# A conditioned, quantised feed-forward block on one core: the condition product as four 32x32 quadrants, without a block diagonal

## The chip, the cores and the metric

The kernel runs on one core of a Trainium2 chip. The metric is the device time of one execution in microseconds; three runs of the kernel before are shown. A core has five engines that run at the same time, each through its own list of instructions in order: TensorE (matmuls, transposes), VectorE, ScalarE, GpSimd (POOL in the rows) and SyncE (SP), whose queue issues the plain transfers. They wait for each other through semaphores only.

## The reference, cut to what matters

`x` is (32 batches, 32 channels, 256 features) in float32. Each batch has a token that picks one of 200 matrices of 32 x 32.

```
xc = einsum('bct,bcd->bdt', x, weights[tok])          # condition: one 32x32 matrix per batch
def linear_bit(x, w, g):
    n  = g * x * rsqrt(mean(x*x, -1) + 1e-8)
    s  = 127 / max(max|n|, 1e-4);  xq = clip(round(n*s), -128, 127) / s
    m  = mean|w|;                  wq = round(tanh(w/(m+1e-8))) * arctanh(m)
    return xq @ wq.T
h   = silu(linear_bit(xc, w1, g1)) * linear_bit(xc, w2, g2)   # 1024 wide
out = x + linear_bit(h, w3, g3)
```

## The kernel before, in words

The 1024 rows (32 batches of 32 channels) are eight tiles of 128 partitions, four batches to a tile; two tiles are a pair. The steps, with the functions that write them:

- **Index and gather.** SP loads the tokens as a 4 x 8 table. VectorE casts them, TensorE multiplies them with `group32` (4 x 128, built by GpSimd) so that each partition holds the first row of its batch's matrix, VectorE adds the channel (`row_idx`), and GpSimd issues eight indirect transfers, `gather(t)` (L238), one a tile, that bring each partition its row of 32 values (`cw_rows`). A pair's two gathers count on one semaphore.
- **Condition.** `diagonal(p)` on VectorE (L489) spreads a pair's rows over a block-diagonal 128 x 128 matrix for each tile; `condition(p)` on TensorE (L742) does one full matmul per tile in float32, which the chip runs as two passes. Both tiles of a pair lie in one PSUM bank: pairs 0 and 1 in the two banks of `a_ps`, pairs 2 and 3 in `y_ps`.
- **Weights.** For each of three weights, halves are summed in magnitude (`abs_sum_half`: ScalarE, and VectorE for two halves), `total(m)` on TensorE (L731) adds over the partitions, `mean(m)` on VectorE (L499) makes the scale, `tanh(m)` on ScalarE rounds to integers, `w_turn(m, h)` transposes on TensorE, and `keep_w(m, h)` copies to SBUF.
- **x.** `x_squares(p)` (ScalarE), `x_roots(p)` (GpSimd), `x_gains(p)` (VectorE, L533: the products with g1 and g2), `x_peak_of(p)`, `x_scales(p)` (VectorE), `x_round(p)` (GpSimd for g1, ScalarE for g2), `x_turn(p)` (TensorE), `x_keep(p)` (VectorE).
- **Hidden, for each tile t.** `up_a(t)`, `up_v(t)` (TensorE, into `a_ps` and `v_ps`, which are not doubled: `up_a(t+1)` waits for `silu(t)`, `up_v(t+1)` for `hidden(t)`), `silu(t)` (ScalarE), `hidden(t)` (VectorE), `squares(t)` (ScalarE), `gain(t)` and `h_roots(t)` (GpSimd), `peak_of`, `step_of`, `scale_of` (VectorE), `rounding(t)` (ScalarE). `turn(t)` on SP transposes by a transfer for the first six tiles; the last two go by TensorE (`h_turn`, `keep_h`). `down(t)` (TensorE), `residual(t)` (VectorE), `store(t)` (SP).
- **Small steps.** `logarithm()` and `arctanh()` make the factor of the weights, with two table loads on ScalarE; `deq_of(t)` makes the scale of the output.

What sets the order is written out by hand: each engine's block ends in a list of calls, and an engine does nothing else while it waits for the next call's semaphore. Two places matter for the change: `mean(0)` is called behind `diagonal(0)` on VectorE, and `w_turn(0, 0)` behind `condition(0)` on TensorE.

Of the kernel before, what the change touches and what calls it, by code (L numbers as in the profile page):

```python
# [8 lines left out]
INT32 = mybir.dt.int32  # L9
UINT32 = mybir.dt.uint32  # L10
ALU = mybir.AluOpType
# [3 lines left out]
P = 128  # L15
# [24 lines left out]
def adaln_ffn(nc, x, cond, cond_w, w1, g1, w2, g2, w3, g3, out):  # L40
    ctx = ExitStack()
    with ctx:
# [16 lines left out]
        cond_i = sb("cond_i", [PER_TILE, TILES], INT32)  # L59
# [7 lines left out]
        group32 = sb("group32", [PER_TILE, P])  # L67
        blocks = sb("blocks", [P, PER_TILE, CHAN])
# [6 lines left out]
        cond_f = sb("cond_f", [PER_TILE, TILES])  # L75
        row_idx = sb("row_idx", [P, TILES], INT32)
        cw_rows = sb("cw_rows", [P, TILES, CHAN])
        cw_diag = sb("cw_diag", [P, TILES, P])
# [44 lines left out]
        xc_ps = [bank.rearrange("p (t f) -> p t f", t=2) for bank in (a_ps[:, 0:HALF], a_ps[:, HALF:], y_ps[0][:, :], y_ps[1][:, :])]  # L123
        xt_ps = [y_ps[0][:, :].bitcast(FP16), y_ps[1][:, :].bitcast(FP16), t_ps[0][:, :], t_ps[1][:, :]]
        idx_ps = v_ps[:, 16:16 + TILES]
# [7 lines left out]
        cw_in = [sem(f"cw_in{p}") for p in range(PAIRS)]  # L133
        ht_in = [sem(f"ht{i}_in") for i in range(TURNED)]

        group_made, part_made, ones_made, ident_made = sem("group_made"), sem("part_made"), sem("ones_made"), sem("ident_made")
        blocks_made, roots_made, lift_made = sem("blocks_made"), sem("roots_made"), sem("lift_made")
        cond_cast, chan_made, idx_summed, idx_ready, diag_ready = sem("cond_cast"), sem("chan_made"), sem("idx_summed"), sem("idx_ready"), sem("diag_ready")
# [25 lines left out]
        def _(sp):  # L164
# [17 lines left out]
            sp.dma_start(cond_i[:], cond.rearrange("(t b) -> b t", b=PER_TILE), allow_slow_non_contiguous=True).then_inc(cond_in, 16)  # L182
# [22 lines left out]
            turn(3)  # L205
            store(0)
            store(1)
            turn(4)
# [10 lines left out]
        def _(pool):  # L219

            pool.memset(group32[:], float(CHAN)).then_inc(group_made, 1)
            pool.wait_ge(group_made, 1)
            pool.affine_select(out=group32[:], in_=group32[:], compare_op=ALU.is_ge, fill=0.0, base=0,
                               pattern=[[1, P]], channel_multiplier=-CHAN).then_inc(group_made, 1)
            pool.wait_ge(group_made, 2)
            pool.affine_select(out=group32[:], in_=group32[:], compare_op=ALU.is_ge, fill=0.0, base=CHAN - 1,
                               pattern=[[-1, P]], channel_multiplier=CHAN).then_inc(group_made, 1)
            pool.iota(part_i[:], [[0, 1]], base=0, channel_multiplier=1).then_inc(part_made, 1)
            pool.memset(ones[:], 1.0).then_inc(ones_made, 1)
            pool.memset(blocks[:], 1.0).then_inc(blocks_made, 1)  # L230
# [683 lines left out]
```

## Time and profile before

| | us |
|---|---|
| three runs | 71.31, 71.49, 71.95 (median 71.49) |
| span of the profiled execution | 68.9 |
| around the span, against the median | 2.6 |
| VectorE busy | 52.7 (76%), 107 instructions |
| ScalarE busy | 47.0 (68%), 72 |
| GpSimd busy | 46.5 (68%), 78 |
| TensorE matmuls busy | 44.3 (64%), 270 |

The profiled execution has no time of its own beside its span; what lies around the span (launch and end) is taken as the distance to the median of the three runs. The profile gives the busy time of each engine, a row of 40 slices with the busy share in tenths, a chain of waits followed back from the last instruction, and groups of instructions by line. Times in the rows count from the span's start.

### The profile page before, as it was taken

The numbers are of one execution on the slowest core, as the hardware profiler recorded it, in microseconds if no ns is written. First come the engines' busy times: TensorE is split into PE (matmuls) and PEld (weight loads), VectorE is DVE, ScalarE is ACT, GpSimd is POOL, SyncE is SP. The second block draws the span as 40 slices with busy tenths as digits, with TensorE's granted clock in tenths as the row PEclk, the third lists the DMA queues.
The fourth block names the chain that finished last, engine by engine and source line by source line (L and its number), as shares of the span: only waits on it lengthen the run. The fifth ranks groups of instructions, "written<-read, shape, count | busy, mean of one in ns | idle before, by whom it ended". The sixth has DMA issues, their size and how long they took to land.

```text
span 68.9 us, 978 instructions
## 1 busy us (share of the span) xinstructions
PE 44.3 (64%) x270; PEld 26.8 (39%) x270; DVE 52.7 (76%) x107; ACT 47.0 (68%) x72; POOL 46.5 (68%) x78
## 2 busy tenths in 40 slices
PE   0300230989466999669646967989999520998940
PEld 0200220657356885123514352243635400656620
DVE  0200602739899879999999999999999999998830
ACT  5206150879999999889996798999994897060000
POOL 5677688675276675789988769999698399800000
PEclk9999999999996589999999999999999999559999
DMA  0499999999100000000000007434272096902222
GB/s 0 85 369 363 351 297 326 421 366 342 47 0 0 0 0 0 10 0 5 0 5 0 0 0 152 93 65 97 55 141 88 27 131 120 261 4 76 75 77 76
DMA packets 11705, 7.79 MB, mean 113 GB/s; under 512 B 6836, under 2 KB 11316, under 8 KB 11700
## 3 DMA queue, kind: packets, MB, share of 16 engines
q1 hardware_dynamic: 11444, 7.60, 39.1%
q0 software_dynamic: 256, 0.13, 0.7%
q8 instruction: 2, 0.03, 0.2%
q14 instruction: 3, 0.02, 0.1%
HBM read 5.11 MB, written 1.05 MB: 89 GB/s over the span
## 4 chain that ended last, share of the span: by engine, by line
DVE 31%; PE 19%; DMA 16%; issue 13%; ACT 11%; POOL 4%; DVEq 0%; POOLq 0%
DMA cw_rows<-in_L_cond_weights,row_idx 9%; DVE hid L573 8%; PE y_ps L847 8%; ACT w_int L376 6%; DVE h_peak L582 5%; DMA hr_t<-hr 5%; PE t_ps L767 4%; DVE xg L539 3%; DVE x_peak L544 3%; ACT abs_values L371 3%; DVE w_t L526 3%; PE y_ps L790 2%; DMA cond_i<-in_itok_B 2%; POOL h_root L313 2%; PE y_ps L747 2%
## 5 line engine op out<-in xcount | busy, mean ns | idle before, releaser
L322 POOL TENSOR_TENSOR hg<-hid,g_all 128x1024 f32<-128x1024 f32 x7 | 16.5, 2364 | 2.5 <-ACT hr L427 1.8
L427 ACT ACTIVATE hr<-hg,h_scale 128x1024 int16<-128x1024 f32 x7 | 8.0, 1147 | 4.1 <-DVE h_scale L596 4.1
L573 DVE SCALAR_TENSOR_TENSOR hid<-v_ps,x_deq,gate 128x1024 f32<-128x1024 f32 x8 | 10.2, 1278 | 0.0
L242 POOL DMA_INDIRECT cw_rows<-in_L_cond_weights,row_idx x8 | 7.9, 984 | 3.0 <-issue 2.2
L847 PE MATMUL y_ps<-w_t,hr_t 128*128 128x256 f16 x64 | 9.8, 305 | 0.0
L582 DVE TENSOR_REDUCE h_peak<-hg 128x1 f32<-128x1024 f32 x8 | 9.6, 1204 | 0.0
L798 PE MATMUL a_ps<-w_t,xq_t 128*128 128x512 bf16 x32 | 8.2, 380 | 1.6 <-DVE xq_t L562 0.9
L798 PE MATMUL v_ps<-w_t,xq_t 128*128 128x512 bf16 x32 | 8.3, 381 | 1.1 <-DVE hid L573 0.9
L411 ACT ACTIVATE gate<-a_ps,x_deq 128x1024 f32<-128x1024 f32 x8 | 8.8, 1106 | 0.1
L419 ACT ACTIVATE h_sq_junk<-hid 128x1024 bf16<-128x1024 f32 x8 | 8.4, 1045 | 0.6 <-DVE hid L573 0.6
L376 ACT ACTIVATE w_int<-w_sb,inv_mean 128x2048 int16<-128x2048 f32 x3 | 6.0, 1995 | 2.8 <-DVE inv_mean L504 2.8
L371 ACT ACTIVATE abs_values<-w_sb 128x1024 bf16<-128x1024 f32 x4 | 4.2, 1054 | 5.1 <-DMA w_sb<-in_L_ffn_w 5.1
L847 PEld LDWEIGHTS y_ps<-w_t,hr_t 128*128 128x128 f16 x64 | 6.3, 108 | 2.2 <-issue 0.2
L737 PE MATMUL v_ps<-abs_sum,ones 128*128 128x1 f32 x12 | 2.4, 300 | 6.5 <-DVE abs_sum L486 5.0
L313 POOL TENSOR_TENSOR h_root<-h_base,roots 128x2 f32<-128x2 f32 x8 | 5.6, 697 | 0.7
L747 PE MATMUL a_ps<-x_sb,cw_diag 128*128 128x256 f32 x8 | 4.1, 674 | 2.8 <-DVE cw_diag L495 2.8
L495 DVE TENSOR_TENSOR cw_diag<-cw_rows,blocks 128x256 f32<-128x256 f32 x4 | 1.8, 455 | 4.9 <-DMA cw_rows<-in_L_cond_weights,row_idx 4.9
L767 PE MATMUL t_ps<-ident,w_int 128*128 128x128 f16 x48 | 4.3, 249 | 1.8 <-ACT w_int L376 1.8
L737 PEld LDWEIGHTS v_ps<-abs_sum,ones 128*128 128x128 f32 x12 | 2.5, 277 | 6.8 <-issue 5.1
L798 PEld LDWEIGHTS a_ps<-w_t,xq_t 128*128 128x128 bf16 x32 | 2.8, 97 | 5.9 <-ACT gate L411 3.5
L486 DVE TENSOR_REDUCE abs_sum<-w_sb 128x1 f32<-128x1024 f32 x2 | 2.4, 1214 | 3.4 <-DMA w_sb<-in_L_ffn_w 3.4
L845 PE MATMUL y_ps<-lifted,tiny 1*128 1x256 f16 x8 | 2.3, 290 | 4.1 <-DMA hr_t<-hr 3.0
(87 smaller groups left out, 91.5 us busy)
## 6 DMA issues: line engine op xcount, KB each, us to landing
w_sb<-in_L_ffn_w SPq DMA_DIRECT2D x6, 512.0 KB, 6.7
x_sb<-in_x SPq DMA_DIRECT2D x4, 256.0 KB, 8.7
out<-x_sb SPq DMA_DIRECT2D x8, 128.0 KB, 1.8
g_all<-in_L_ffn_g SPq DMA_DIRECT2D x1, 512.0 KB, 10.4
g<-in_L_ffn_g SPq DMA_DIRECT2D x2, 128.0 KB, 7.4
cw_rows<-in_L_cond_weights,row_idx POOLq DMA_INDIRECT x8, 5.8
hr_t<-hr SPq DMA_TRANSPOSE x6, 3.1
cond_i<-in_itok_B SPq DMA_DIRECT2D x1, 0.1 KB
```

Source lines behind the costliest of these rows:

```text
L242: pool.indirect_dma_start(cw_rows[:, t, :], None, cond_rows, bass.IndirectOffsetOnAxis(ap=row_idx[:, t:t + 1].bitcast(UINT32), axis=0)).th ...
L313: pool.tensor_tensor(h_root[:, r], h_base[:, r:r + 1].to_broadcast([P, 2]), roots[:, :, 0], ALU.pow).then_inc(hroot_ready, 1)
L322: pool.tensor_tensor(hg[:, t % 2], hid[:, t % 2], g3_all[:], ALU.mult).then_inc(hg_ready, 1)
L376: act.activation(w_int[m][:], w_sb[m][:], ACT.Tanh, scale=inv_mean[:, m:m + 1]).then_inc(w_rounded, 1)
L411: act.activation(gate[:, t % 2], a_ps[:], ACT.Silu, scale=x_deq[:, t // 2, 0, t % 2:t % 2 + 1]).then_inc(gate_ready, 1)
L419: act.activation(h_sq_junk[:, t % 2], hid[:, t % 2], ACT.Square, accum_out=h_ss[:, r:r + 1]).then_inc(hss_ready, 1)
L427: act.activation(hr[:, t % 2], hg[:, t % 2], ACT.Copy, scale=h_scale[:, r:r + 1], bias=LIFT).then_inc(hr_ready, 1)
L573: dve.scalar_tensor_tensor(hid[:, t % 2], v_ps[:], x_deq[:, t // 2, 1, t % 2:t % 2 + 1], gate[:, t % 2], ALU.mult, ALU.mult).then_inc(hid_ ...
L582: dve.tensor_reduce(h_peak[:, r:r + 1], hg[:, t % 2], AX.X, ALU.max, apply_absolute_value=True).then_inc(hpeak_ready, 1)
L767: last = pe.transpose(t_ps[h][:, o:o + P], v.bitcast(FP16), ident[:])
L798: last = pe.matmul(out_ps[:, n * HALF:(n + 1) * HALF], xq_t[:, which, c, t * P:(t + 1) * P], w_t[which][:, c, n * HALF:(n + 1) * HALF], st ...
L847: last = pe.matmul(y, hr_t[:, t % TURNED, j, :].bitcast(FP16), w_t[2][:, j, :], start=False, stop=(j == KH - 1))
```

## The change

- **Index.** The tokens are loaded to all 128 partitions. GpSimd makes `own_batch` (32 where the partition belongs to the batch, 0 elsewhere); VectorE multiplies and sums over the four batches. No cast, no matmul.
- **Condition.** `diagonal` and its tiles are gone. `condition(p, i)` does one tile, as four matmuls of 32 x 32, each with `tile_position` at its own rows and columns of the array, straight from `cw_rows`. A tile waits for its own gather only.
- **Banks.** Pair 0's two tiles lie in the two banks of `a_ps`; pair 1 lies in `y_ps[1]`, pair 2 in `y_ps[0]`, pair 3 in `y_ps[1]`. `x_squares(0)` waits tile by tile.
- **g products.** `x_gains` is one instruction for pairs 1 to 3 (128 x 1024), and for pair 0 one for each tile.
- **Order.** All lists of calls are new.

The core of the diff, orders shortened:

```diff
-        xc_ps = [bank.rearrange("p (t f) -> p t f", t=2) for bank in (a_ps[:, 0:HALF], a_ps[:, HALF:], y_ps[0][:, :], y_ps[1][:, :])]
+        xc_ps = [a_ps[:, :].rearrange("p (t f) -> p t f", t=2)[:, :, 0:FEAT]] + [y_ps[n][:, :].rearrange("p (t f) -> p t f", t=2) for n in (1, 0, 1)]
...
-            sp.dma_start(cond_i[:], cond.rearrange("(t b) -> b t", b=PER_TILE), allow_slow_non_contiguous=True).then_inc(cond_in, 16)
+            sp.dma_start(cond_i[:].rearrange("p t b -> p (t b)"), cond.partition_broadcast(P)).then_inc(cond_in, 16)
...
+            load_x(1)
             load_w(1, 1)
             load_g12()
-            load_x(1)
             load_w(2, 0)
+            load_x(2)
             load_w(2, 1)
-            load_x(2)
+            load_g3()
             load_x(3)
-            load_g3()
             turn(0)
             turn(1)
             turn(2)
+            store(0)
             turn(3)
-            store(0)
+            turn(4)
             store(1)
-            turn(4)
             turn(5)
```

```diff
 # GpSimd
+            gather(0)
             make_roots()
-            gather(0)
+            make_ident()
             gather(1)
             gather(2)
-            make_ident()
             gather(3)
+            make_lift()
             gather(4)
             gather(5)
             gather(6)
+            x_roots(0)
             gather(7)
-            make_lift()
-            x_roots(0)
+            x_round(0)
             x_roots(1)
-            x_round(0)
             x_round(1)
...
 # ScalarE
             x_squares(1)
+            x_round(0)
             abs_sum_half(2, 1)
             tanh(1)
-            x_round(0)
             x_round(1)
-            logarithm()
             x_squares(2)
             keep_w(1, 0)
+            logarithm()
+            silu(0)
             x_squares(3)
-            silu(0)
+            silu(1)
+            squares(0)
+            tanh(2)
             x_round(2)
-            silu(1)
-            tanh(2)
             silu(2)
-            squares(0)
             squares(1)
+            rounding(0)
             x_round(3)
+            silu(3)
             squares(2)
-            rounding(0)
-            silu(3)
             rounding(1)
...
+            rounding(4)
             silu(7)
-            rounding(4)
+            squares(6)
             rounding(5)
-            squares(6)
```

```diff
 # VectorE, index and g products
-            dve.tensor_copy(cond_f[:], cond_i[:]).then_inc(cond_cast, 1)
+            dve.tensor_tensor(cond_own[:], cond_i[:], own_batch[:].unsqueeze(1).to_broadcast([P, TILES, PER_TILE]), ALU.mult).then_inc(cond_kept, 1)
+            dve.wait_ge(cond_kept, 1)
+            dve.tensor_reduce(first_row[:], cond_own[:], AX.X, ALU.add).then_inc(idx_summed, 1)
...
-                for k in range(2):
-                    dve.tensor_tensor(xg[:, p, k], xc_ps[p],
-                                      g12[:, k, :].unsqueeze(1).to_broadcast([P, 2, FEAT]), ALU.mult).then_inc(xg_ready, 1)
+                    for i in range(2):
+                        dve.wait_ge(xss_ready, i + 1)
+                        dve.tensor_tensor(xg[:, p, :, i], xc_ps[p][:, i].unsqueeze(1).to_broadcast([P, 2, FEAT]), g12[:], ALU.mult).then_inc(xg_ready, 1)
+                else:
+                    dve.wait_ge(xss_ready, 2 * (p + 1))
+                    dve.tensor_tensor(xg[:, p], xc_ps[p].unsqueeze(1).to_broadcast([P, 2, 2, FEAT]),
+                                      g12[:].unsqueeze(2).to_broadcast([P, 2, 2, FEAT]), ALU.mult).then_inc(xg_ready, 2)
 # VectorE, order
             abs_sum_half(0, 1)
-            diagonal(0)
             mean(0)
             abs_sum_half(1, 1)
-            diagonal(1)
             x_gains(0)
             x_peak_of(0)
+            x_scales(0)
             mean(1)
             x_gains(1)
-            x_scales(0)
+            x_keep(0)
             x_peak_of(1)
             x_scales(1)
             mean(2)
-            diagonal(2)
+            keep_w(0, 1)
             arctanh_start()
-            x_keep(0)
-            diagonal(3)
-            keep_w(0, 1)
             x_keep(1)
...
             peak_of(4)
+            step_of(4)
+            hidden(6)
+            scale_of(4)
             deq_of(3)
-            hidden(6)
+            residual(1)
             peak_of(5)
-            step_of(4)
-            scale_of(4)
```

```diff
 # TensorE
-            def condition(p):
-
-                pe.wait_ge(diag_ready, p + 1)
+            def condition(p, i):
+
+                t = 2 * p + i
+                pe.wait_ge(cw_in[t], 16)
                 pe.wait_ge(x_in[p], 16)
                 if p >= 2:
                     pe.wait_ge(xq_ready, p - 1)
-                for i in range(2):
-                    last = pe.matmul(xc_ps[p][:, i, :], cw_diag[:, 2 * p + i, :], x_sb[:, 2 * p + i, :],
-                                     start=True, stop=True)
+                for b in range(PER_TILE):
+                    own = slice(b * CHAN, (b + 1) * CHAN)
+                    last = pe.matmul(xc_ps[p][own, i, :], cw_rows[own, t, :], x_sb[own, t, :], start=True, stop=True,
+                                     tile_position=(b * CHAN, b * CHAN))
                 last.then_inc(xc_ready, 1)
...
             total(0)
-            condition(0)
+            condition(0, 0)
+            condition(0, 1)
             w_turn(0, 0)
-            condition(1)
+            condition(1, 0)
+            condition(1, 1)
             total(1)
+            w_turn(0, 1)
+            x_turn(0)
             total(2)
-            w_turn(0, 1)
+            condition(2, 0)
+            condition(2, 1)
             w_turn(1, 0)
-            x_turn(0)
             x_turn(1)
-            condition(2)
             w_turn(1, 1)
-            condition(3)
+            condition(3, 0)
             up_a(0)
             up_v(0)
+            condition(3, 1)
...
-            up_v(3)
             up_a(3)
             x_turn(2)
             x_turn(3)
+            up_v(3)
             up_a(4)
+            down(0)
             up_v(4)
             up_a(5)
-            down(0)
+            down(1)
             up_v(5)
             up_a(6)
-            down(1)
             up_v(6)
+            down(2)
             up_a(7)
-            down(2)
```

## Rows read from the trace of the kernel before

**Rows 1.** Page, busy tenths in 40 slices of the span, VectorE and ScalarE

```profile
DVE  0200602739899879999999999999999999998830
ACT  5206150879999999889996798999994897060000
```

**Rows 2.** Chain of waits, 2 to 13 us: start, us, what

```profile
2.65 0.58 PE v_ps L724 x2
...
3.79 1.24 POOL cw_rows L242
...
5.33 6.12 DMA cw_rows<-in_L_cond_weights,row_idx
...
12.08 0.17 DVE inv_mean L504
```

**Rows 3.** Timeline, 8 to 20 us: start, us, engine, line, operation, count, idle before

```profile
8.21 0.98 PE L737 MATMUL v_ps<-abs_sum,ones 128*128 128x1 f32 x4 [5.01 <-DVE abs_sum L486]
...
12.03 2.07 PE L747 MATMUL a_ps<-x_sb,cw_diag 128*128 128x256 f32 x4 [2.83 <-DVE cw_diag L495]
...
12.61 1.06 PE L747 MATMUL a_ps<-x_sb,cw_diag 128*128 128x256 f32 x2
...
14.42 1.01 PE L767 MATMUL t_ps<-ident,w_int 128*128 128x128 f16 x8 [0.32 <-ACT w_int L376]
...
18.22 0.17 DVE L504 RECIPROCAL inv_mean<-eps_mean 128x1 f32<-128x1 f32 x1
...
19.21 2.00 ACT L376 ACTIVATE w_int<-w_sb,inv_mean 128x2048 int16<-128x2048 f32 x1
```

**Rows 4.** DMA answer, issues at 3.3 to 3.9 us: size, us from issue to landing

```profile
w_sb<-in_L_ffn_w SPq DMA_DIRECT2D x1, 512.0 KB, 7.3
...
cw_rows<-in_L_cond_weights,row_idx POOLq DMA_INDIRECT x1, 6.3
...
g<-in_L_ffn_g SPq DMA_DIRECT2D x1, 128.0 KB, 7.4
```

**Rows 5.** Condition passes by tile: ns min/median/max, first and last start

```profile
L747 PE MATMUL a_ps<-x_sb,cw_diag x8: 634/634/795, 12.0 to 16.8; 128*128 128x256 f32 x8
L747 PE MATMUL y_ps<-x_sb,cw_diag x8: 379/379/743, 24.0 to 26.4; 128*128 128x256 f32 x8
```

**Rows 6.** TensorE by stretch: busy (instructions), granted clock, DMA share, GB/s

```profile
12.00:18.00 6.00, 5.64 (x20) 1.00 0.93 341
18.00:21.00 3.00, 1.04 (x12) 1.00 0.00 1
21.50:24.50 3.00, 2.98 (x25) 0.50 0.00 0
24.50:29.00 4.50, 4.02 (x24) 0.99 0.01 4
```

**Rows 7.** Timeline, 22 to 40 us

```profile
22.15 1.87 PE L790 MATMUL y_ps<-ident,xr 128*128 128x128 f16 x16
...
24.34 1.28 ACT L402 ACT_TABLE_LOAD   x1
...
26.52 1.28 DVE L539 TENSOR_TENSOR xg<-y_ps,g 128x512 f32<-128x512 f32 x2
...
27.98 1.14 ACT L411 ACTIVATE gate<-a_ps,x_deq 128x1024 f32<-128x1024 f32 x1
...
29.42 1.28 DVE L573 SCALAR_TENSOR_TENSOR hid<-v_ps,x_deq,gate 128x1024 f32<-128x1024 f32 x1
...
39.13 0.16 DVE L596 RECIPROCAL h_scale<-h_step 128x1 f32<-128x1 f32 x1
...
39.75 1.05 PE L790 MATMUL t_ps<-ident,xr 128*128 128x128 f16 x16
```

**Rows 8.** Groups by line and form: busy us, mean ns, idle before

```profile
L539 DVE TENSOR_TENSOR xg<-a_ps,g 128x512 f32<-128x512 f32 x4 | 2.6, 682 | 0.0
...
L495 DVE TENSOR_TENSOR cw_diag<-cw_rows,blocks 128x256 f32<-128x256 f32 x4 | 1.8, 455 | 4.9 <-DMA cw_rows<-in_L_cond_weights,row_idx 4.9
```

**Rows 9.** Page, DMA issues, then timeline, 53 to 67 us

```profile
hr_t<-hr SPq DMA_TRANSPOSE x6, 3.1
...
53.76 2.26 ACT L427 ACTIVATE hr<-hg,h_scale 128x1024 int16<-128x1024 f32 x2 [1.20 <-DVE h_scale L596]
...
54.84 1.28 DVE L573 SCALAR_TENSOR_TENSOR hid<-v_ps,x_deq,gate 128x1024 f32<-128x1024 f32 x1
...
60.10 1.19 DVE L582 TENSOR_REDUCE h_peak<-hg 128x1 f32<-128x1024 f32 x1
...
66.32 0.48 DVE L613 SCALAR_TENSOR_TENSOR x_sb<-y_ps,h_deq,x_sb 128x256 f32<-128x256 f32 x1 [0.70 <-PE y_ps L847]
```

More of the change, by code:

```diff
@@ L66, in adaln_ffn @@
         tiny = sb("tiny", [1, P], FP16)
-        group32 = sb("group32", [PER_TILE, P])
-        blocks = sb("blocks", [P, PER_TILE, CHAN])
+        own_batch = sb("own_batch", [P, PER_TILE])
         part_i = sb("part_i", [P, 1], INT32)
@@ L662, in _ @@
             x_peak_of(3)
+            peak_of(0)
             keep_w(2, 0)
+            step_of(0)
+            keep_w(2, 1)
+            scale_of(0)
             x_scales(3)
-            keep_w(2, 1)
             hidden(2)
-            peak_of(0)
-            step_of(0)
-            scale_of(0)
             keep_lift()
+            deq_of(0)
             peak_of(1)
+            x_keep(2)
+            x_keep(3)
             step_of(1)
-            x_keep(2)
             scale_of(1)
             hidden(3)
-            x_keep(3)
             peak_of(2)
-            deq_of(0)
+            deq_of(1)
             step_of(2)
             scale_of(2)
-            deq_of(1)
             hidden(4)
             peak_of(3)
+            residual(0)
+            step_of(3)
             deq_of(2)
-            step_of(3)
             scale_of(3)
             hidden(5)
-            residual(0)
             peak_of(4)
+            step_of(4)
+            hidden(6)
+            scale_of(4)
             deq_of(3)
-            hidden(6)
+            residual(1)
             peak_of(5)
-            step_of(4)
-            scale_of(4)
-            residual(1)
             residual(2)
             step_of(5)
+            deq_of(4)
             scale_of(5)
             hidden(7)
+            peak_of(6)
+            gain_last(7)
+            step_of(6)
             residual(3)
-            gain_last(7)
-            peak_of(6)
-            deq_of(4)
-            step_of(6)
-            deq_of(5)
             scale_of(6)
             peak_of(7)
-            deq_of(6)
+            residual(4)
             step_of(7)
             scale_of(7)
-            residual(4)
             rounding_last(7)
             keep_h(6)
+            deq_of(5)
+            keep_h(7)
             residual(5)
+            deq_of(6)
+            residual(6)
             deq_of(7)
-            keep_h(7)
-            residual(6)
             residual(7)
@@ L721, in _ @@
         def _(pe):
-            pe.wait_ge(group_made, 3)
-            pe.wait_ge(cond_cast, 1)
-            pe.matmul(idx_ps, group32[:], cond_f[:], start=True, stop=True).then_inc(idx_summed, 1)
             def total(m):
@@ L805, in up_a @@
                     pe.wait_ge(wq_v, 1)
-                    pe.wait_ge(xg_ready, 4)
+                    pe.wait_ge(xg_ready, 2)
                 else:
```

67 lines of the change are left out of this document (25 added, 42 removed).

## The prediction

> **What bounds the kernel now.** I read four views in this order: the busy digits, the chain of waits, the timeline, and the durations by form. The digits [rows 1] show two regimes. Until about 14 us VectorE and ScalarE wait; from about 15 to 57 us VectorE is nearly always at work and ScalarE is too until the middle. The chain [rows 2] says what the first regime waits for: the token numbers, a small matmul that turns them into row indices, one gather issued by GpSimd, and 6.12 us until the second gather lands at 11.46. VectorE then builds the block diagonal, and only behind it, at 12.08, the reciprocal that lets ScalarE start the first tanh. Yet the matmuls of that total were over at 8.21 + 0.98 = 9.19 [rows 3]. So 2.8 us of the first tanh's lateness come from a queue: mean(0) stands behind diagonal(0) on VectorE. In the second regime a saving counts only where VectorE or ScalarE starts its unbroken stretch earlier, or has less in it.
>
> **Start.** Removed: the cast, the 4-partition matmul (0.58) and its semaphores; added: a wait for three small GpSimd steps (done near 1.9, by the same kind of steps that fill this time now) and two VectorE operations of 32 elements. The cast and the matmul take 2.33 to 3.32; two operations of about 0.17 with 0.06 between them end 0.5 us sooner, and a broadcast read of the tokens may cost 0 to 0.4 of it. I take the first gather at 3.4 instead of 3.79 and, with its 6.3 us to landing [rows 4], down at 9.7. Five memsets and the identity (0.25 and 1.0 with its waits) now stand ahead of gather 1, which so moves from 5.33 to 6.0 and lands at 12.1, not 11.46; gathers 2 and 3 land near 13.6 and 14.9, as now within 0.6. Gather 7 goes behind x_roots(0), to about 15.5; its landing near 21 is needed at 26, so it costs nothing unless that wait grows by 5 us.
> On SP's queue x(1) goes ahead of half a weight and of g1 and g2: the half weight (3.32 plus 7.3 now) lands about 0.9 later, near 11.6, g at 13.1 instead of 12.2 (3.86 and 4.84 plus 7.4, 7.3, and one 256 KB load more) [rows 4]. x_gains(0) starts at 15.20 now, so this cover is 2 us, in the new order 0.
>
> **The quadrants.** A condition tile is now two full-array passes; it becomes eight passes of 32 by 32, two for each quadrant. The trace has no such pass. Its lower bound is today's tile: four passes took 2.07, a second pass starts 0.43 behind the first, and one lasts 0.63 [rows 3, 5], so a tile costs about 1.2 at the lower clock; at the higher one 379 ns a pass gives 0.65 [rows 5]. The upper bound is eight passes in a row: 1.2 + 6 x 0.43 = 3.8, and 2.0 at the higher. In between: if the quadrants run beside each other but each one's second pass waits for its first in program order, five pass times remain, 2.5 and 1.3. I take 1.5 and 0.8, near the lower end, because the passes touch separate rows and columns of the array and separate PSUM partitions and each loads only a quarter of the weight columns; the nearest row, a two-pass matmul on 4 partitions, took 0.58 in all [rows 2].
> The Trainium skill (TensorE: Matmul & The Clock Gate, Part 3) has tiles at different positions run concurrently, some 4 ns apart, in program order; no row here shows two matmuls at once. By it the tile would be at the lower bound.
>
> **The walk to 22 us.** total(0) ends at 9.19, mean(0) follows at 9.25, tanh(0) runs 9.65 to 11.65 instead of 12.27 to 14.27. Tile 0 is done at 11.2, tile 1 (gather at 12.1) at 13.6. w_turn(0,0) stands behind them on TensorE: 13.5 to 14.5, not 14.42 to 15.43. So 0.9 of tanh's 2.6 us remains; the rest is lost to gather 1. Then ScalarE is a row: keep_w 1.02, abs_sum 1.0, x_squares(1) 0.75, x_round(0) 0.8, abs_sum 1.0, tanh(1) 2.0, starting at 14.6: tanh(1) ends at 21.2, as now (19.21 + 2.00) [rows 3], but with x_round(0) already behind it, worth 0.8. VectorE does x_gains(0) by 14.8, the peak by 16.0, the scales by 16.5; mean(1) is at 17.1, now 18.22 [rows 3]. x_keep(0) is put ahead of x_peak_of(1), so VectorE waits there for x_turn(0).
>
> **The clock decides what follows.** From 12 to 18 TensorE is busy 5.64 of 6 us, yet eight transposes took 1.01, 126 ns each, about the pace (16 in 1.87) that they have where the granted clock is 0.50, or 1.2 GHz. It then does little for 3 us, is granted 0.50 from 21.5 to 24.5, and 0.99 after [rows 3, 6]. The record's 1.00 before the first fall is not borne out by these durations. At the 0.50 the sixteen transposes of x took 1.87; at 2.4 GHz they took 1.05 [rows 7]. In the new order the work between 18 and 21 (x_turn(0), total(2), condition(2)) fills that gap, so I take the higher level from 18 on: x_turn(0) 18.2 to 19.2, x_keep(0) to 19.9, peak and scales(1) to 21.5, x_round(1) to 22.4, condition(2) 19.9 to 21.6, w_turn(1,0) to 22.2, x_turn(1) to 23.5, w_turn(1,1) to 24.1, keep_w(1,1) to 24.8. The two diagonals that stood in VectorE's busy stretch (of 4, 1.8 us in all [rows 8]) are gone: 1.0. x_gains(2) starts at 24.8 instead of 26.52, merged (two of 0.68, together 1.28; merged I take 1.21: 0.07 for each of three pairs).
>
> **22 to 39 us.** ScalarE: x_squares(2) to 23.1, keep_w(1,0) to 24.2, the logarithm with two table loads of 1.28 to 27.0, silu(0) at 27.0, now 27.98 [rows 7]. hidden(0) starts at 28.1, now 29.42 [rows 7]; hidden(1) ends at 31.7, 1.4 sooner than now. Then come x_peak_of(3), peak_of(0), keep_w twice, the scales and hidden(2), some 5.5 us: this ends at 37.2, where now it is 39.3 [rows 7]. Lead: 2.1 us.
>
> **39 us to the end.** The lead shrinks. TensorE has down(0) ahead of up_v(4) and down(1) ahead of up_v(5): each waits for a transposing transfer (median 3.1 us [rows 9], sent after rounding(0) and (1)). hr(1) is ready near 41.9, so down(1) can't start before 45.4; up_v(5) ends at 47.7, hidden(5) at 48.95. With residual(0) already done that compares with 49.8: lead 0.8. step_of(4) and scale_of(4) no longer stand behind peak_of(5), so rounding(4) leaves at 51.7 instead of 53.76; but silu(7) is behind rounding(4), so hidden(7) starts at 54.4, now 54.84. peak_of(7) starts at 59.4, now 60.10, and the last residual, after the same tail of about 6.7 us, at 65.3 instead of 66.32 [rows 9]. Sum: -0.5 (start of hidden(7)) to -1.0; I take 0.95 for the whole.
>
> The profiled span is 68.9. The runs' median is 71.49, 2.6 above it, and I keep this distance: 67.95 + 2.6 = 70.5.
>
> **Rivals.**
> *Five pass times for a tile.* For it: passes of one quadrant write the same sums. Against: only that order is known, not how they queue. It adds 1.0 a tile: tiles 0 and 1 end at 12.2 and 14.4, condition(1,1) near 17.5 if the clock rises meanwhile, tanh(1) ends 0.9 later than in the walk, up_v(0) and silu(1) follow 0.9 late, and about half of the lead is left: 71.0. If the clock stays low as well, x_turn(0) ends at 20.0 and x_gains(2) starts at 27.1: nothing is won, 71.5. Together 0.28, most of it within 1%.
> *Slower: the quadrants run one after another.* Then tile 1 is done at 17.2, w_turn(0,0) at 18.2, condition(1,1) at 20.5 to 25, mean(1) at 21 or later against 18.22, and tanh(1) at 25.1 against 21.2. ScalarE's row is 3.9 late, less the 0.9 of x_round(0): +3.0, 74.5. It decides from a tile of about 2.8 us on. The separate PSUM partitions speak against it. The Trainium skill (TensorEngine Tiling, Restrictions and Gotchas, Gotcha 1) says that different row tiles cannot access one PSUM bank at the same time; the four quadrants of a tile do share one bank. No row here shows this; by that rule the time is this rival's. Chance 0.12.
> *Slower by orders.* The transposes' waits put ahead of up_v(4) and up_v(5), and silu(2) put behind tanh(2) and x_round(2), may cost more than the lead: +0.8 to +1.5, 72.6. Chance 0.10.
> *The lead survives.* If transposes land in 3.1 rather than 3.5 us and down() never blocks, 1.6 to 2.1 remains: 69.6. Chance 0.12.
> *The forecast*, 70.1 to 70.9: 0.38.
>
> Within 1% (70.78 to 72.2) is about what a measurement can tell from no change. Faster by more: most of the forecast, the surviving lead and a little of the first rival, 0.50. Within: 0.28. Slower: 0.22. For 8 in 10 the range runs from 69.4 to 72.6, which leaves out the serial quadrants and the far ends. The forecast's own range is 70.1 to 70.9.
>
> **What would show it.** inv_mean(0) near 9.5 and tanh(0) near 9.7; the second condition tile done by 13.6 (2.5 us a tile: first rival; 3.8: second); the granted clock without a fall between 20 and 25; x_gains(2) at 24.8, hidden(0) near 28; hidden(2) ending near 37; TensorE's wait ahead of down(1); the last residual at 65.3. A gather 1 later than 12.5, a clock that falls to 0.50, or a tile above 2 us make the prediction wrong on the slow side.

## The result

| | us |
|---|---|
| changed kernel, 20 runs | 71.57 median (71.11 to 72.21) |
| kernel before, 20 runs beside them | 71.59 median (70.73 to 72.85) |
| ratio | 1.0085, 95% interval 1.0049 to 1.0121 |
| profiled execution of the changed kernel | span 70.2, time 71.91 |

The forecast was 70.5, faster by 1.4%. The medians are equal. The ratio leaves out executions that are over 1.5% above the fastest of their kernel, which takes more from the kernel before with its wider spread, and says slower by 0.85%. The traces of the two kernels are not of executions at the same place in their spreads: that of the changed kernel took 71.91, 0.3 above its median, and that of before was near 70.6 (see the measure, below), about 1.0 under it. Of the 1.3 us between the two spans (68.9 and 70.2) the medians show nothing.

The chain of waits of the changed kernel (start, us, what) shows the first surprise:

```profile
0.79 3.57 DMA cond_i<-in_itok_B
...
5.45 1.24 POOL cw_rows L233
...
7.93 5.53 DMA cw_rows<-in_L_cond_weights,row_idx
...
13.51 1.08 PE a_ps L727 x8
```

The token load takes 3.57 us, where that of the kernel before took 1.51 in its own chain. The gather that lands last before tile 1 is issued at 7.93 and is down at 13.46; before, 5.33 and 11.46 [rows 2]. The timeline of the changed kernel up to 30 us:

```profile
4.98 0.17 DVE L474 TENSOR_TENSOR row_idx<-first_row,chan_i 128x8 int32<-128x8 f32 x1
...
10.13 0.16 DVE L488 RECIPROCAL inv_mean<-eps_mean 128x1 f32<-128x1 f32 x1
...
11.55 1.08 PE L727 MATMUL a_ps<-x_sb,cw_rows 32*32 32x256 f32 x8 [1.65 <-DMA cw_rows<-in_L_cond_weights,row_idx]
...
14.52 1.03 PE L747 MATMUL t_ps<-ident,w_int 128*128 128x128 f16 x8
...
19.31 1.01 PE L770 MATMUL y_ps<-ident,xr 128*128 128x128 f16 x8
...
20.09 2.00 ACT L367 ACTIVATE w_int<-w_sb,inv_mean 128x2048 int16<-128x2048 f32 x1
...
26.25 1.21 DVE L526 TENSOR_TENSOR xg<-y_ps,g 128x1024 f32<-128x1024 f32 x1
...
28.04 1.11 ACT L402 ACTIVATE gate<-a_ps,x_deq 128x1024 f32<-128x1024 f32 x1
...
29.50 1.28 DVE L560 SCALAR_TENSOR_TENSOR hid<-v_ps,x_deq,gate 128x1024 f32<-128x1024 f32 x1
```

inv_mean(0) is 2.0 us sooner than before, and at w_turn(0,0) (14.52 against 14.42) nothing of it is left [rows 2, 3]. The second tanh is 0.9 late, silu(0) and hidden(0) stand where they stood [rows 3, 7]. The timeline from 36 us on:

```profile
36.77 0.15 DVE L583 RECIPROCAL h_scale<-h_step 128x1 f32<-128x1 f32 x1
...
46.90 0.28 PE L825 MATMUL y_ps<-lifted,tiny 1*128 1x256 f16 x1 [1.28 <-DMA hr_t<-hr]
...
49.12 1.28 DVE L560 SCALAR_TENSOR_TENSOR hid<-v_ps,x_deq,gate 128x1024 f32<-128x1024 f32 x1 [0.67 <-PE v_ps L778]
...
59.66 1.20 DVE L569 TENSOR_REDUCE h_peak<-hg 128x1 f32<-128x1024 f32 x1
...
60.48 0.39 PE L825 MATMUL y_ps<-lifted,tiny 1*128 1x256 f16 x1 [1.83 <-DMA hr_t<-hr]
...
62.48 1.91 PE L810 MATMUL t_ps<-ident,hr 128*128 128x128 f16 x16
...
64.72 1.62 PE L827 MATMUL y_ps<-w_t,hr_t 128*128 128x256 f16 x8
...
67.56 0.48 DVE L600 SCALAR_TENSOR_TENSOR x_sb<-y_ps,h_deq,x_sb 128x256 f32<-128x256 f32 x1 [0.52 <-PE y_ps L827]
```

h_scale(0) is 2.4 us ahead of before (39.13 [rows 7]); hidden(5), after down(1) has waited for its transfer, is behind. peak_of(7) is 0.4 ahead (60.10 [rows 9]), yet the last residual is 1.24 behind. Between them TensorE is slow: its stretches (busy, instructions, granted clock, DMA share, GB/s) show how.

```profile
58.50:60.00 1.50, 0.15 (x2) 0.70 1.02 216
60.00:61.00 1.00, 0.52 (x3) 0.50 0.59 200
...
64.00:65.00 1.00, 1.00 (x7) 0.50 0.00 0
65.00:66.00 1.00, 1.00 (x7) 0.54 0.00 0
66.00:67.00 1.00, 1.00 (x9) 1.00 0.38 131
```

The granted clock is 0.50 from 59.1 to 65.9. A second trace of this kernel (after_again, below) has it for half as long (3.4 us).

### The profile page after: what moved, and what is told of

It is laid out like the page before. It is cut to its first block, busy times and chain, and to the rows that moved or that the text cites. A ratio compares the mean times of both kernels' runs of the same rounds, so it can differ in the third digit from the quotient of the medians.

```text
span 70.2 us, 1063 instructions
## 1 busy us (share of the span) xinstructions
PE 45.9 (65%) x313; PEld 25.9 (37%) x316; DVE 50.7 (72%) x101; ACT 46.9 (67%) x72; POOL 44.9 (64%) x75
## 3 DMA queue, kind: packets, MB, share of 16 engines
HBM read 5.13 MB, written 1.05 MB: 88 GB/s over the span
## 4 chain that ended last, share of the span: by engine, by line
PE 26%; DMA 22%; ACT 19%; DVE 14%; issue 11%; POOL 3%; DVEq 0%; ACTq 0%; POOLq 0%
DMA hr_t<-hr 9%; DMA cw_rows<-in_L_cond_weights,row_idx 8%; PE y_ps L827 8%; DMA cond_i<-in_itok_B 5%; PE t_ps L747 4%; ACT gate L402 4%; DVE h_peak L569 3%; ACT hr L418 3%; ACT w_int L367 3%; PE y_ps L727 3%; PE t_ps L810 2%; ACT h_sq_junk L410 2%; DVE hid L560 2%; ACT L390 2%; PE y_ps L825 2%
## 5 line engine op out<-in xcount | busy, mean ns | idle before, releaser
L715 PE MATMUL v_ps<-abs_sum,ones 128*128 128x1 f32 x12 | 3.0, 353 | 8.9 <-DVE abs_sum L480 8.9
L747 PE MATMUL t_ps<-ident,w_int 128*128 128x128 f16 x48 | 4.8, 267 | 1.6 <-ACT w_int L367 1.6
L268 POOL TENSOR_SCALAR xr<-xg,x_scale 128x256 f32<-128x256 f32 x8 | 3.7, 477 | 3.1 <-DVE x_scale L542 3.0
L747 PEld LDWEIGHTS t_ps<-ident,w_int 128*128 128x128 f16 x48 | 4.0, 126 | 3.8 <-ACT w_int L367 2.1
L727 PE MATMUL y_ps<-x_sb,cw_rows 32*32 32x256 f32 x48 | 5.1, 547 | 0.4 <-DVE xq_t L549 0.4
```

The lines of the kernel that those rows point to most:

```text
L727: last = pe.matmul(xc_ps[p][own, i, :], cw_rows[own, t, :], x_sb[own, t, :], start=True, stop=True, tile_position=(b * CHAN, b * CHAN))
L747: last = pe.transpose(t_ps[h][:, o:o + P], v.bitcast(FP16), ident[:])
```

## The experiments

The medians below are of runs beside the kernel before; ratios are to it. Two theories were set against each other first. A: the start is late because of the token load, and all behind it. B: the start is absorbed, and the loss is in the orders and the clock of the tail.

**e1, the old index path in the changed kernel.**

```diff
-sp.dma_start(cond_i[:].rearrange("p t b -> p (t b)"), cond.partition_broadcast(P)).then_inc(cond_in, 16)
+sp.dma_start(cond_i[:], cond.rearrange("(t b) -> b t", b=PER_TILE), allow_slow_non_contiguous=True).then_inc(cond_in, 16)
...
+dve.tensor_copy(cond_f[:], cond_i[:]).then_inc(cond_kept, 1)
+pe.matmul(idx_ps, group32[:], cond_f[:], start=True, stop=True).then_inc(idx_summed, 1)
```

> The changed kernel with the token load and index path of before (4 x 8 table, cast, small matmul) and nothing else undone. Theory A (the start: the load of the tokens to 128 partitions landed 3.57 us after its issue against 1.51, and everything behind the gathers is late by it): row_idx near 3.3 instead of 4.98, the second gather lands near 11.8 instead of 13.46, the first half weight at 5.35 instead of 6.05, and the time falls by 1.0 to 1.5 us, to 0.985 to 0.995 of the kernel before. Rival B (the start is absorbed; the loss is in the orders from 40 us on and in the clock of the tail): row_idx moves likewise, but the time falls by less than 0.3 us, ratio 1.005 to 1.01.

70.10 us (69.47 to 71.01), ratio 0.9924 (0.9863 to 0.9985). The traced execution took 70.91, so that both it and the trace of the changed kernel lie above their medians, and both have the clock at 0.50 for 6.8 us in the tail. Its chain, and then its timeline:

```profile
0.79 1.51 DMA cond_i<-in_itok_B
...
6.26 6.23 DMA cw_rows<-in_L_cond_weights,row_idx
```

```profile
27.06 1.11 ACT L402 ACTIVATE gate<-a_ps,x_deq 128x1024 f32<-128x1024 f32 x1
...
54.31 1.28 DVE L557 SCALAR_TENSOR_TENSOR hid<-v_ps,x_deq,gate 128x1024 f32<-128x1024 f32 x1
...
66.55 0.48 DVE L597 SCALAR_TENSOR_TENSOR x_sb<-y_ps,h_deq,x_sb 128x256 f32<-128x256 f32 x1 [0.52 <-PE y_ps L829]
```

row_idx is back at 3.31, and every later step of the timeline is about 1.0 us sooner than in the changed kernel: w_turn(0,0) 13.54, silu(0) 27.06, hidden(7) 54.31, last residual 66.55. Theory A holds for 1.0 us of the span and 1.2 to 1.5 of the medians (71.57 and, in the second measurement below, 71.27). The load and what comes with it cost more than the matmul that they replace.

**e2, gathers 0 to 2 ahead of the memsets and the identity.**

```diff
             gather(0)
+            gather(1)
+            gather(2)
             make_roots()
             make_ident()
-            gather(1)
-            gather(2)
```

> The changed kernel with gathers 0, 1 and 2 issued ahead of the five memsets and the identity. Theory A: gather 1 is issued at 7.0 instead of 7.93 and lands near 12.6 instead of 13.46; w_turn(0,0) starts near 13.7; the time falls by 0.4 to 0.8 us. Rival B: the landing moves, the time stays within 0.2 us.

71.07 us (70.34 to 71.81), ratio 1.0084 (1.0033 to 1.0135). Gather 1 is issued at 7.07 instead of 7.93, w_turn(0,0) starts at 13.95 instead of 14.52, the last residual is at 66.71 instead of 67.56; but in the second trace of the changed kernel, without this edit, it is at 66.65. The medians differ by 0.2 to 0.5, the ratio not at all: unclear. It is taken up again in e12 and e14.

**e4, the quadrants alone, in the kernel before.** The condition takes its rows straight from the gathers; `diagonal` and its calls are gone; index path, banks, products and orders are those of before.

```diff
-                pe.wait_ge(diag_ready, p + 1)
+                pe.wait_ge(cw_in[p], 32)
...
-                    last = pe.matmul(xc_ps[p][:, i, :], cw_diag[:, 2 * p + i, :], x_sb[:, 2 * p + i, :],
-                                     start=True, stop=True)
+                    for b in range(PER_TILE):
+                        own = slice(b * CHAN, (b + 1) * CHAN)
+                        last = pe.matmul(xc_ps[p][own, i, :], cw_rows[own, 2 * p + i, :], x_sb[own, 2 * p + i, :], start=True, stop=True,
+                                         tile_position=(b * CHAN, b * CHAN))
```

> The kernel before with one part of the change: conditions as quadrants straight from the gathered rows, no diagonal on VectorE, a pair still waits for both gathers, banks and all other orders as before. If the quadrants and the freed VectorE are worth something by themselves: inv_mean(0) at 9.5 instead of 12.08, tanh(0) at 9.7, the time falls by 0.5 to 1.2 us (ratio 0.983 to 0.993). If the orders of before can't use it (TensorE's w_turn(0,0) still behind the gathers, ScalarE's list unchanged): within 0.3 us of before, ratio 0.996 to 1.004.

70.12 us (69.35 to 71.15), ratio 0.9933 (0.9874 to 0.9992). A gain of 0.5 to 1.2 us was expected of the part; by medians it is 1.3 (71.41 beside it), by the ratio 0.5, whose interval nearly reaches no change. Its timeline:

```profile
9.53 0.16 DVE L487 RECIPROCAL inv_mean<-eps_mean 128x1 f32<-128x1 f32 x1
9.73 2.00 ACT L369 ACTIVATE w_int<-w_sb,inv_mean 128x2048 int16<-128x2048 f32 x1
...
11.20 1.93 PE L728 MATMUL a_ps<-x_sb,cw_rows 32*32 32x256 f32 x16 [1.89 <-DMA cw_rows<-in_L_cond_weights,row_idx]
...
13.06 1.03 PE L748 MATMUL t_ps<-ident,w_int 128*128 128x128 f16 x8
```

Sixteen quadrant passes (two tiles) take 1.93, where four full passes took 2.07 [rows 3]. w_turn(0,0) is 1.4 us ahead of before.

**e5, eight idle matmuls about down(4) in the changed kernel.** They write a_ps, which nobody reads after silu(7).

```diff
             down(3)
+            pe.wait_ge(gate_ready, TILES)
+            for i in range(4):
+                pe.matmul(a_ps[:, 0:HALF], xq_t[:, 0, 0, 0:P], w_t[0][:, 0, 0:HALF], start=True, stop=True)
             down(4)
+            for i in range(4):
+                pe.matmul(a_ps[:, 0:HALF], xq_t[:, 0, 0, 0:P], w_t[0][:, 0, 0:HALF], start=True, stop=True)
```

> The changed kernel with four idle matmuls of 512 columns ahead of down(4) and four behind it, written to a_ps, which nobody reads any more. Rival B's part on the clock: the granted clock falls to 0.50 at about 59 us while TensorE waits for the transposing transfers, and stays until 65.6; kept busy it does not fall, the two h_turns take 1.1 us together instead of 1.9, down(5) and down(6) 1.05 each instead of 1.9 and 1.6, and the time falls by 0.7 to 1.5 us. If the low clock is hidden by VectorE's own chain (peak_of(7), rounding_last): within 0.3 us.

69.94 us (69.31 to 70.31), ratio 0.9906 (0.9857 to 0.9955). TensorE in the tail:

```profile
60.44 0.28 PE L825 MATMUL y_ps<-lifted,tiny 1*128 1x256 f16 x1 [0.96 <-DMA hr_t<-hr]
60.65 1.05 PE L827 MATMUL y_ps<-w_t,hr_t 128*128 128x256 f16 x8
61.53 0.61 PE L810 MATMUL t_ps<-ident,hr 128*128 128x128 f16 x8
62.38 0.62 PE L810 MATMUL t_ps<-ident,hr 128*128 128x128 f16 x8 [0.24 <-DVE hr L615]
62.99 0.28 PE L825 MATMUL y_ps<-lifted,tiny 1*128 1x256 f16 x1
```

down(5) starts where it started (60.44 against 60.48), so nothing ahead of it changed; from there down(6) is reached in 2.55 us instead of 3.9. The last residual is at 65.61, 1.95 sooner, and 1.04 sooner than in the second trace of the changed kernel; the medians, 1.3 to 1.6 apart, lie between. Rival B holds too, for the clock: the granted clock never leaves 1.00 in this trace.

**The changed kernel again, and e6: both remedies (e1 and e5) in one.**

> The changed kernel itself, beside the three below, as their common measure: 71.1 to 71.9 us, a row_idx at 5.0, the second gather down near 13.5, the token load 3.5 to 3.7 us from issue to landing. If the load's 3.57 us was an accident of one run, row_idx is near 4 here.

71.27 us (71.02 to 71.99), ratio 1.0052 (1.0004 to 1.0099). The token load took 3.40 us from issue to landing: no accident. The tail is another matter. This execution took 71.03, with a span of 69.3:

```profile
60.19 0.39 PE L825 MATMUL y_ps<-lifted,tiny 1*128 1x256 f16 x1 [1.83 <-DMA hr_t<-hr]
...
64.32 1.05 PE L827 MATMUL y_ps<-w_t,hr_t 128*128 128x256 f16 x8
...
66.65 0.48 DVE L600 SCALAR_TENSOR_TENSOR x_sb<-y_ps,h_deq,x_sb 128x256 f32<-128x256 f32 x1 [0.48 <-PE y_ps L827]
```

The order is the same, TensorE idles twice as in the first trace (1.80 and 1.83 us), the two transfers are 3.1 us apart, and yet the clock is at 0.50 only from about 60.0 to 63.2: down(6) takes 1.05 instead of 1.62, and the last residual is 0.9 sooner. So the same program has a low stretch of 6.8 us in one execution and of 3.4 in another, and the order alone does not set which.

> The changed kernel with the index path of before and the eight idle matmuls about down(4). If the start (about 1.0 us by the index path) and the clock of the tail (1.5 us or so) are separate causes, they add: 2.0 to 2.8 us under the changed kernel, 68.8 to 69.4 us, last residual near 64.6. If one hides the other, the time is that of the tail kernel alone, 69.9.

68.48 us (68.14 to 68.93), ratio 0.9650 (0.9591 to 0.9709). Measured once more, beside e13 and e14:

> e6 once more beside the others, as their common measure: 68.3 to 68.7.

68.64 us (68.23 to 68.89), ratio 0.9556 (0.9507 to 0.9604). 2.6 to 3.1 us under the changed kernel (2.8 against the 71.27 beside it), where e1 and e5 give 2.5 to 3.1 together: the two causes are separate and add.

**e7 and e8, the same eight idle matmuls in the orders of before.**

> The kernel before with quadrants alone (70.1) and the idle matmuls. In its orders both last transfers land together and TensorE's low phase ends at 62, so it is mostly hidden behind VectorE's chain: 0.2 to 0.6 us under 70.1, 69.5 to 69.9. If the clock of the tail is what spreads the runs, the spread (now 69.35 to 71.15) shrinks to under 1 us.

> The kernel before with the idle matmuls alone. If the low clock of the tail cost the changed kernel more than it costs the kernel before: the gain here is under 0.7 us (70.7 to 71.4) against 1.6 us there. If both pay alike: 69.8 to 70.0, and the clock explains nothing of the comparison.

e7 (e4 with them): 70.41 us (69.04 to 71.19), ratio 0.9751 (0.9661 to 0.9841). e8 (the kernel before with them): 70.72 (69.89 to 72.57), ratio 0.9881 (0.9841 to 0.9921). e7 missed its expectation in time and spread. e8 gains 0.7 by medians (71.38 beside it), at the edge of the branch in which the changed kernel pays more for its tail than the kernel before; its spread did not shrink. Both traces are of executions above the median, that of e8 at 72.41. Its TensorE:

```profile
55.62 1.03 PE L890 MATMUL a_ps<-w_t,xq_t 128*128 128x512 bf16 x4
59.32 0.33 PE L845 MATMUL y_ps<-lifted,tiny 1*128 1x256 f16 x1 [2.68 <-DMA hr_t<-hr]
59.58 1.89 PE L847 MATMUL y_ps<-w_t,hr_t 128*128 128x256 f16 x8
61.26 1.81 PE L893 MATMUL a_ps<-w_t,xq_t 128*128 128x512 bf16 x4
63.00 0.28 PE L845 MATMUL y_ps<-lifted,tiny 1*128 1x256 f16 x1
```

In the orders of before the last two transfers land together. Four matmuls left 2.7 us of idling uncovered, the clock fell all the same, and the four behind down(4), now 1.81 us long, kept down(5) back. That the executions of e8 at 69.9 to 70.4 went another way is not shown. So this pair is no fair measure, and e9 was made.

**e9, the kernel before with ten idle matmuls, all ahead of down(4).**

> The kernel before with ten idle matmuls, all ahead of down(4), where its TensorE waits 3 us for the transfer; none stands between down(4) and down(5), where e8 delayed down(5) to 63.0. If the low clock of the tail also costs the kernel before: down(4) near 58.5 with 379 or 305 ns matmuls instead of 0.2 us pitch, h_turn(6) near 61.4, time 70.4 to 70.9 and a narrower spread. If its tail is bound by VectorE's chain (peak_of(7), rounding_last), the time stays within 0.4 us of 71.4 and the last residual at 66.3 or so.

70.49 us (69.92 to 71.29), ratio 0.9851 (0.9783 to 0.9920). In its trace down(4) and down(5) run at the higher level. So the kernel before pays for the clock of its tail too, about 1.0 us by medians (71.51 beside it), the changed one 1.3 to 1.6. What the changed kernel pays more is 0.3 to 0.6, and only this bears on the comparison. The last residual of this trace is at 66.44, no sooner than in the trace of before (66.32 [rows 9]); but this execution took 70.79, above its median, and that of before was near the low end. No trace of a median execution of before was kept.

**e10, up_v(5) ahead of down(1)**, on e6.

```diff
-            down(1)
             up_v(5)
+            down(1)
             up_a(6)
```

> e6 (old index path, idle matmuls, 68.48) with down(1) behind up_v(5) instead of ahead of it. Theory: of the lead of the middle, about 0.8 us is lost because up_v(5) stands behind down(1), which waits 1.4 us for its transfer; here up_v(5) starts at 44.8 instead of 46.3, hidden(5) at 46.7 instead of 47.4, and the time falls by 0.3 to 0.7 us, to 67.8 to 68.2. Rival: GpSimd's gains or ScalarE's rounding set the pace there: hidden(5) moves, the end doesn't (68.3 to 68.6).

68.11 us (67.81 to 68.35), ratio 0.9549 (0.9494 to 0.9604). hidden(5) starts 3.13 us behind hidden(4), in the two traces of e6 3.97 and 3.67 (its first: 43.45 and 47.42).

**e12, the early gathers**, on e6:

> e6 (68.48) with gathers 0, 1 and 2 ahead of the memsets and the identity. Gather 1 is issued at 5.3 instead of 6.26 and lands near 11.4 instead of 12.06; condition(0, 1) at 11.4 and w_turn(0, 0) at 12.5 instead of 13.12. If what stands behind the gathers still sets the start: 0.3 to 0.7 us less, 67.8 to 68.2. If tanh(0), which ends at 11.9, or the weights bound it by then: under 0.3 us.

68.15 us (67.83 to 68.98), ratio 0.9538 (0.9480 to 0.9597). Gather 1 issued at 5.34, w_turn(0,0) at 12.09. Each of the two is 0.3 to 0.5 under the medians of e6, which were taken at other times, and the intervals of the ratios overlap with those of e6. The last residual of e12 is at 63.90; in the two traces of e6 it is at 63.97 and 64.41.

**e11, the token load with the queue to itself.** SP waits for the tokens before it issues the weights.

```diff
+            sp.wait_ge(cond_in, 16)
             load_w(0, 0)
```

> The changed kernel with SP waiting for the tokens before it issues the first weight half. If the load of 128 rows of 128 bytes is slow by itself: row_idx stays near 4.8 to 5.0, and the weights are late by 3 us or more. If it is slow because its packets share the queues with the weights': the tokens land in about 1.5 to 2 us, row_idx at 3.0, and the weights are late by 1.5 us.

One run, 71.3 us. The load's issue row (size, us to landing), and the packets from 0.8 to 5 us:

```profile
cond_i<-in_itok_B SPq DMA_DIRECT2D x1, 16.0 KB, 2.9
...
GB/s 0 0 0 0 0 0 0 0 0 5 12 11 11 12 11 11 11 11 11 11 11 11 11 6 0 0 0 0 0 0 0 0 0 0 0 0 0 29 156 59
DMA packets 169, 0.04 MB, mean 10 GB/s; under 512 B 144, under 2 KB 169, under 8 KB 169
```

Alone it still needs 2.9: over 128 small packets pass at 11 GB/s for 1.5 us (15 slices of 0.105). So by this one run 1.4 us of the 2.1 is the load's own, and the rest (0.5 to 0.7, against 3.40 and 3.57) comes from sharing with the weights. The run shows one thing more: tanh(0) starts at 12.13, 1.8 us later than in the changed kernel, and w_turn(0,0) at 14.28, 0.2 sooner. In the changed kernel tanh(0) is over at 12.33 and w_turn(0,0) starts at 14.52: there the gathers bound it, not the weights.

**e13, e4 with ten idle matmuls ahead of down(4)**, the measure for the new orders.

> The kernel before with quadrants alone and ten idle matmuls, all ahead of down(4). It is the measure for the new orders, with the clock of the tail taken out on both sides: against e6 (old index path, new banks, merged products, new orders, idle matmuls; 68.48). If the new orders by themselves are worth something: this is 69.1 to 69.6. If the quadrants are all of the gain and the orders give nothing: 68.3 to 68.7.

69.99 us (69.08 to 70.61), ratio 0.9654 (0.9593 to 0.9714), 1.35 above e6 beside it. The median lies above both branches of the expectation. The new orders, with the banks and merged products, are worth something once both costs are off. How much is not settled, and the three were not taken apart: in this kernel's trace the clock held to 62.9 us and then fell (down(6) 1.46, down(7) 1.89), and its six runs lie in two clumps, near 69.3 and 70.5. The lower clump is 0.6 above e6.

**e15, e1 with ScalarE's last roundings in the order of before.**

```diff
-            rounding(4)
             silu(7)
-            squares(6)
+            rounding(4)
             rounding(5)
+            squares(6)
```

> e1 (old index path, new orders, no idle matmuls; 70.10) with ScalarE's order of before at the end: silu(7), rounding(4), rounding(5), squares(6). If the gap between the last two transfers (down(4) at 56.2, down(5) at 59.3, with TensorE idle ahead of each) is what stretches the low phase to 6.7 us: down(5) starts within 2.2 us of down(4), the low phase is under 4 us, 69.4 to 69.8. If the low phase comes whatever the gap: 70.0 or more.

71.25 us (69.47 to 71.73), in two clumps. The median lies in the branch in which the low phase comes whatever the gap. In the traced execution, of the lower clump (69.48), the gap from down(4) to down(5) is 2.4 us instead of 3.1 and the low phase is 3.4 us long and over by 61; but four of six runs are above 71, and the changed kernel has as short a low phase with the gap of 3.1 (after_again). The gap is not shown to set the length. When the clock rises again in the tail stays open.

**e14, e6 with e10 and e12.**

> e6 with both steps that moved a wait: gathers 0 to 2 ahead of the memsets and the identity, and up_v(5) ahead of down(1). If the two (0.33 and 0.37 us by medians of different calls) are separate: 67.6 to 67.9. If the second only returns what the first gains: 68.0 to 68.2.

67.55 us (67.11 to 68.05), ratio 0.9403 (0.9349 to 0.9457), against 68.64 for e6 beside it: 1.1 us. The two steps by themselves (e10 and e12) come to 0.7 against the first e6 and to 1.0 against this one: they add, and that they do more is not shown. The timeline of e6, second run, and then of e14:

```profile
45.64 0.28 PE L827 MATMUL y_ps<-lifted,tiny 1*128 1x256 f16 x1 [1.13 <-DMA hr_t<-hr]
...
47.85 1.28 DVE L557 SCALAR_TENSOR_TENSOR hid<-v_ps,x_deq,gate 128x1024 f32<-128x1024 f32 x1 [0.50 <-PE v_ps L780]
...
64.41 0.48 DVE L597 SCALAR_TENSOR_TENSOR x_sb<-y_ps,h_deq,x_sb 128x256 f32<-128x256 f32 x1 [0.48 <-PE y_ps L829]
```

```profile
12.30 1.03 PE L749 MATMUL t_ps<-ident,w_int 128*128 128x128 f16 x8
...
46.97 1.28 DVE L557 SCALAR_TENSOR_TENSOR hid<-v_ps,x_deq,gate 128x1024 f32<-128x1024 f32 x1
...
63.69 0.48 DVE L597 SCALAR_TENSOR_TENSOR x_sb<-y_ps,h_deq,x_sb 128x256 f32<-128x256 f32 x1 [0.47 <-PE y_ps L829]
```

The wait ahead of down(1) is gone, hidden(5) is 0.9 sooner and the end 0.7; hidden(4) is already 0.3 sooner. The median is under those of both the kernel before and the changed one.

## Why the prediction was wrong

**The measure.** I took the profiled span of 68.9 for the middle of the runs and laid 2.6 around it. All later profiles whose own time is known lie 1.7 to 1.8 below it (70.2 and 71.91). The profiled execution of before was then near 70.6, one of its fastest. The walk describes such an execution, and 70.5 lays its gain of 0.95 on the median. Against that the changed kernel's median is 1.07 late. Its trace is 2.25 late against the walk's span (67.95), and the second trace (69.3) 1.35: part of the 2.25 is only that one of the shortest executions of before was set against one of the changed kernel above its median.

**The start: the step that failed.** I gave the broadcast read of the tokens "0 to 0.4" us of cost, with no row for it; no run shows so small a cost. It was 2.06 (1.51 to 3.57), row_idx came at 4.98 and not near 3.0, and gather 1 landed at 13.46, not 12.1. The half weight behind it was late too: the first abs_sum on VectorE at 7.55 instead of 6.85. e1 prices this at 1.0 us of the end and 1.2 to 1.5 of the median, as much as the whole miss of 1.07; e11 tells that most of it is the load's own. With this one term taken back the walk comes true as far as the tail: e1 has w_turn(0,0) at 13.54 (forecast 13.5), silu(0) at 27.06 (27.0), hidden(7) at 54.31 (54.4), though hidden(2) between them ends at 38.20, not 37.2; the last residual is at 66.55, not 65.3. It should have stood beside the rows of small packets, with an upper bound as far as the quadrants had.

**The memsets ahead of gather 1** were priced rightly: the walk put 2.6 us between the issues of gathers 0 and 1, and it was 2.48 (5.45 to 7.93). e2 and e12 start w_turn(0,0) 0.6 and 1.0 sooner without them; what this is worth at the end is between 0.1 and 0.5 and not settled.

**The quadrants: right, and better than taken.** 1.08 us a tile at the lower clock (I took 1.5, bounds 1.2 and 3.8) and 0.63 at the higher. The serial rival (chance 0.12) is refuted: eight passes of 630 ns each fit in 1.08 us, so they overlap; their weight loads come four at a time, 0.43 apart. The first rival, five pass times, falls with the same number. The Trainium skill (TensorEngine Tiling (Array Packing), Restrictions and Gotchas, Gotcha 1) says that different row tiles cannot access one PSUM bank at the same time. The trace disagrees for these diagonal quadrants, which write separate partitions of one bank in 1.08 us. The Trainium skill (TensorE: Matmul & The Clock Gate, Part 3) has tiles at different positions run concurrently. The trace agrees, by the same 1.08 us.

**The first clock step: wrong in its reason.** I expected the higher level from 18 us on, because condition(2) and x_turn(0) fill TensorE's gap. The eight transposes of x_turn(0) at 19.31 took 1.01 us, 126 ns apart, and condition(2) at 21.26 took 1.93 for two tiles: the lower level until past 24, as before. I had also read rows 7 wrongly: its sixteen transposes are those of two pairs, so that my price for x_turn(0), 1.05, was already that of the lower level for the eight it has. For x_turn(0) the two slips cancelled.

**22 to 39 us: the size of the lead.** Forecast 2.1 at hidden(2); h_scale(0) was 2.4 ahead at 36.77, but hidden(2) itself, put behind it and two more steps, started 1.45 later than before (37.91 against 36.46). I had set the end of hidden(2) against 39.3, which in the kernel before is the end of h_scale(0), the last of the same group of steps. Like for like, the group ended at 39.19 against 39.29: a lead of 0.1, not 2.1. Of the missing 2.0, 1.6 was there at the end of hidden(1) (33.27 against 31.7), and 1.0 of that goes with the token load (32.29 in e1).

**39 us on: the mechanism was right.** down(1) waited 1.28 us for its transfer, up_v(5) stood behind it and hidden(5) came 1.0 later than before (49.12 against 48.10). With residual(0) already done, as in the forecast, hidden(5) ends at 50.40 against 49.8: 0.6 behind, not 0.8 ahead. e10 returned 0.5 to 0.8 of it between hidden(4) and hidden(5), and 0.4 to 0.5 of the median. I had charged the wait to the sum, but from a lead of 2.1 that the trace does not have.

**The tail: the second step that failed.** I let the last 6.7 us pass unchanged, at no price. From peak_of(7) to the last residual it took 7.9 us in one trace and 7.3 in the other (59.37 to 66.65), against 6.2 before [rows 9]. The new order sends turn(4) at 54.30 and turn(5) at 57.38, 3.1 us apart, and TensorE idles twice, 1.8 us each. The clock falls at 59.1 and stays at 0.50 to 65.9, right through down(5), the h_turns and down(6), which are the path; in the other trace it is back by 63.2. In the trace of before it is 0.50 from 58.8 to 62.2; down(4) and down(5) are slow there too, but VectorE's work was due hardly sooner: at the higher level (e9) the stretch from peak_of(7) takes 5.9 us, 0.3 less, while in the changed kernel (e5) it takes 6.0, 1.3 to 1.9 less. By medians e5 gives 1.3 to 1.6 and e9 1.0, so that the change adds 0.3 to 0.6 in a median execution. That the two idle stretches lengthen the low phase is argued and not shown (e15, after_again).

**The sum.** Forecast: 0.95 us less. Measured: no difference of the medians, 0.85% more by the ratio. In medians, with the old token load and idle matmuls on both sides, the change is worth 1.9 to 2.0 us (e9 70.49, e6 68.48 and 68.64). From this go 1.2 to 1.5 for the token load and 0.3 to 0.6 for what the tail's clock costs more than before, which leaves between 0.5 less and 0.2 more. The medians are of different times, so that this holds to a few tenths. The forecast's gain was there and was covered by two costs that I had not priced, the token load before all. The slower rival that I priced (orders, +0.8 to +1.5) named the transposes' waits, which were real and cost 0.4 to 0.5 by the median (e10), already inside the 1.9 to 2.0.

## What to carry to other kernels

A load that replaces a matmul needs its own row or an upper bound: count its packets, not its bytes, above all where the first gather waits for it. Where an order moves two late transfers apart, ask what TensorE does in the gaps and at what clock it runs the path behind them, and trace more than one execution before the clock is put down to the order. And place the profiled execution among the runs before a sum is laid on its span.

## What the runs showed of the hardware

- 128 rows of 128 bytes, all from one source, took 2.9 us to land alone (one run) and 3.4 to 3.6 beside weights; 32 single elements took 1.51 beside weights.
- Four float32 matmuls of 32 x 32 x 256 on the diagonal of the array take about as long as one of 128 x 128 x 256: two tiles 1.93 us against 2.07 at the lower clock, one tile 1.08 there and 0.63 at the higher.
- Merging the g products gave 1.21 us for 1024 elements, against 1.28 for two of 512.
- Idle matmuls bought 1.0 us in the kernel before (e9) and 1.3 to 1.6 in the changed one (e5). With four of them between two transfers that had already landed, the kernel before gained 0.7 with its spread of 2.7 us (e8), and on the quadrants alone nothing can be told: the median is 0.3 higher and the ratio lower (e7).
- The same program, in two executions, had the granted clock at 0.50 in its tail for 6.8 us (71.91) and for 3.4 us (71.03).
- The record of the granted clock says 1.00 before its first fall, while the passes take the time of the lower level (630 against 371 ns).
